# A transformer layer on eight cores: order of the x loads and warming products, output projection by halves of heads, down product by banks

## The chip, the cores and the metric

One Trainium2 chip, eight cores of it, each of which computes one eighth of the output positions. The metric is the device time of the slowest core in microseconds (us); lower is better. Engines in the profile: PE is TensorE (PEld its weight loads), DVE is VectorE, ACT is ScalarE, POOL is GpSimd, SP is SyncE, which here only issues transfers and waits.

## What is computed

The input x is 2 x 512 x 512 in float32. Attention has 32 query heads and 8 key and value heads of 16, rotary embedding and a causal mask; the feed-forward part has 1376 inner columns, weights that are -s, 0 or +s, and is truncated to int8 twice.

```
x = x + layernorm(attention(layernorm(x)) @ Wo.T)
g, u = layernorm(x) / 128 @ w_gate.T, layernorm(x) / 128 @ w_up.T
inter = trunc(clip(silu(g) * u * 128, -128, 127)).astype(int8)
down = inter @ w_down.T
x = x + layernorm(trunc(clip(down * 128, -128, 127)).astype(int8))
```

## The kernel before

Four cores share a batch; each takes every fourth position (128 of 512) as queries, in an order that puts its own positions first in each of four blocks of 128 (x[:, t, :], t = 0 to 3), and computes keys and values of all 512. Each engine runs one list of instructions in order; semaphores tie them. The order is written out by hand.

**Loads.** SP issues x0, the identity and mask, x1, wk, the rotary tables, wq, wv, then gate and up weights by chunk (gu0, own, gu1, wo, gu2, gu3) and, when the first weights are used up, wd, which takes their place in memory. ACT issues x2 and x3 from its own queue before anything else.

**Start.** VectorE and ScalarE normalise each block of x (statistics line 510, root 354, normalised at 506); TensorE transposes it (line 717) and ScalarE copies it out (358). `keep_warm` (line 765) issues products of zeros that nobody reads, WARM_LOAD[t] of them ahead of block t. After wk has landed come the key projections (722), then queries and values. Keys and queries are rotated by VectorE (535 to 538) and written as a high half, rounded to the matmul format, and the rest, stacked side by side (`high_stacked`, line 370; 339, 545), transposed and copied out as kT and qT (384, 551, 391).

**Weights in two parts.** Gate, up and down weights are used as a rounded high part (guh, wdh) and the remainder (gul, wdl). `high(name)` on ScalarE (line 377) makes guh a slice at a time, between its other steps in the order written in SCALAR; it waits for the transfer of the whole chunk. GpSimd makes gul of chunks 0 and 1 (346), VectorE that of chunks 2 and 3 (629) and both parts of wd (611, 613).

**Attention.** For each pair of key heads TensorE computes scores for the row maxima (`max_unit`, 813), VectorE reduces them, the maxima come back as extra rows of qT (866, 430), TensorE computes the scores transposed (834), ScalarE exponentiates (436), and `times_v` multiplies with v by halves of the heads (848). ATTENTION is TensorE's order of these steps. After a half's last product ("O") ScalarE copies the sums (`pv_sb`, 441), TensorE transposes them back to positions, VectorE divides by the sums of the exponentials into `o_nat` (619, 621). Then TensorE transposes o_nat, ScalarE copies `oT` (446) and TensorE multiplies with wo in two column halves (890). VectorE's statistics of each (638) and the normalisation follow; ten more warming products cover it.

**Feed-forward.** x2, transposed and in two parts, meets gate and up weights in four chunks of 384, 384, 352 and 256 columns, 24 products each (910). ScalarE takes silu (470), VectorE multiplies and truncates (683 to 693), TensorE transposes the int8 values as floats (717), ScalarE copies them (461), and the down product (927) adds each block of 128 rows with wdh and wdl into one bank of 512 columns. At the end VectorE truncates it, in four steps that read the bank (669, 670) and two subtractions (675), takes statistics and normalises in two column halves, which SP and ACT store.

## Time and profile before

| | us |
|---|---|
| median of 3 runs | 99.27 (98.64 to 100.22) |
| profiled execution, device time | 99.39 |
| its span, slowest core (core 3), first to last instruction | 97.3 |
| spans of the eight cores | 94.1 to 97.3 |
| TensorE busy on core 3 | 83.3 (86%) |
| VectorE busy | 69.0 (71%) |
| ScalarE busy | 48.9 (50%) |
| GpSimd busy | 29.4 (30%) |

The time of a run is the device time; the span leaves out what lies before the first and behind the last instruction. Busy shares are averages over stages that have different limits.

### The profile page before, as it was taken

The numbers are of one execution on the slowest core, as the hardware profiler recorded it, in microseconds if no ns is written. First come the engines' busy times: TensorE is split into PE (matmuls) and PEld (weight loads), VectorE is DVE, ScalarE is ACT, GpSimd is POOL, SyncE is SP. The second block draws the span as 40 slices with busy tenths as digits, with TensorE's granted clock in tenths as the row PEclk, the third lists the DMA queues.
The fourth block names the chain that finished last, engine by engine and source line by source line (L and its number), as shares of the span: only waits on it lengthen the run. The fifth ranks groups of instructions, "written<-read, shape, count | busy, mean of one in ns | idle before, by whom it ended". The sixth has DMA issues, their size and how long they took to land.

```text
span 97.3 us, 1489 instructions; the slowest of 8 cores (94.1 to 97.3 us)
## 1 busy us (share of the span) xinstructions
PE 83.3 (86%) x536; PEld 62.4 (64%) x536; DVE 69.0 (71%) x172; ACT 48.9 (50%) x86; POOL 29.4 (30%) x43
## 2 busy tenths in 40 slices
PE   4935999999899999999997968998999999998100
PEld 1304379999888768675375424863999998985000
DVE  4238913579975897878999977979998457170791
ACT  3201424356787859997769856952722222171010
POOL 7901086356006467969297000000000000000000
PEclk9997599999999999999999999999999999999975
DMA  1989999999999999840000000000000000000003
GB/s 13 234 254 330 278 333 308 330 343 327 340 347 339 366 303 315 287 177 0 0 0 0 7 0 0 0 0 0 0 0 0 7 0 0 0 0 0 0 0 111
DMA packets 2599, 13.02 MB, mean 134 GB/s; under 512 B 288, under 2 KB 800, under 8 KB 1696
## 3 DMA queue, kind: packets, MB, share of 16 engines
q1 hardware_dynamic: 2160, 12.27, 39.2%
q10 hardware_dynamic: 432, 0.66, 2.4%
q8 instruction: 4, 0.07, 0.2%
q14 instruction: 3, 0.02, 0.1%
HBM read 12.66 MB, written 0.26 MB: 133 GB/s over the span
## 4 chain that ended last, share of the span: by engine, by line
PE 69%; DVE 13%; ACT 6%; DMA 6%; issue 3%; DVEq 0%; ACTq 0%
PE ps L910 16%; PE ps L722 9%; PE ps L717 7%; PE ps L813 6%; PE ps L834 6%; DMA x<-x 6%; PE ps L927 6%; PE ps L848 5%; PE ps L765 4%; PE ps L890 4%; PE ps L815 2%; PE ps L866 2%; ACT probs L436 2%; PE ps L837 2%; DVE kT L551 1%
## 5 line engine op out<-in xcount | busy, mean ns | idle before, releaser
L346 POOL TENSOR_TENSOR gul<-gu_raw,guh 128x256 fp32r<-128x256 f32 x24 | 19.6, 845 | 12.2 <-ACT guh L377 12.2
L765 PE MATMUL ps<-warm 128*128 128x512 bf16 x39 | 12.5, 480 | 1.3 <-POOL warm L314 1.3
L436 ACT ACTIVATE probs<-ps 128x384 f32<-128x384 f32 (+1 forms) x24 | 11.8, 531 | 3.4 <-PE ps L837 3.2
L834 PE MATMUL ps<-qT,kT 128*128 128x256 f32 (+2 forms) x32 | 11.7, 410 | 0.0
L813 PE MATMUL ps<-kT,qT 128*128 128x256 f32 (+2 forms) x32 | 11.4, 406 | 0.0
L587 DVE TENSOR_REDUCE mx<-ps 128x1 f32<-128x512 f32 (+1 forms) x16 | 9.5, 619 | 2.3 <-PE ps L815 2.1
L765 PEld LDWEIGHTS ps<-warm 128*128 128x128 bf16 x39 | 4.6, 121 | 7.4 <-issue 4.3
L354 ACT ACTIVATE sd<-mv,epsc 128x1 f32<-128x1 f32 x7 | 2.1, 294 | 13.1 <-DVE mv L499 13.1
L834 PEld LDWEIGHTS ps<-qT,kT 128*128 128x128 f32 x32 | 6.3, 196 | 2.8 <-ACT probs L436 1.5
L613 DVE TENSOR_TENSOR wdl<-wd_raw,wdh 128x1536 fp32r<-128x1536 f32 (+1 forms) x4 | 7.3, 1831 | 0.1
L815 PE MATMUL ps<-maskb,identb 128*128 128x128 bf16 x32 | 7.4, 230 | 0.0
L837 PE MATMUL ps<-identb,maskb 128*128 128x128 bf16 x32 | 7.4, 230 | 0.0
L683 DVE SCALAR_TENSOR_TENSOR f_y<-ps,rstd,f_y 128x192 f32<-128x192 f32 (+2 forms) x8 | 2.8, 391 | 6.1 <-PE ps L910 6.1
L377 ACT ACTIVATE guh<-gu_raw 128x768 fp32r<-128x768 f32 x8 | 6.7, 842 | 0.0
L813 PEld LDWEIGHTS ps<-kT,qT 128*128 128x128 f32 x32 | 6.4, 199 | 0.0
L910 PE MATMUL ps<-gul,x2h 128*128 128x384 f32 (+2 forms) x32 | 6.3, 319 | 0.0
L848 PE MATMUL ps<-probs,vone 128*32 128x512 f32 (+3 forms) x64 | 5.6, 442 | 0.6 <-ACT probs L436 0.6
L470 ACT ACTIVATE f_y<-ps,gate_scale 128x384 f32<-128x384 f32 (+2 forms) x4 | 2.2, 548 | 7.3 <-PE ps L910 7.3
L629 DVE TENSOR_TENSOR gul<-gu_raw,guh_late 128x704 fp32r<-128x704 f32 (+1 forms) x8 | 5.8, 783 | 0.0
L535 DVE TENSOR_TENSOR rope_sum<-ps,tab 128x256 f32<-128x256 f32 x4 | 1.7, 424 | 5.5 <-PE ps L722 5.4
L377 ACT ACTIVATE guh_late<-gu_raw 128x704 fp32r<-128x704 f32 (+1 forms) x8 | 5.3, 708 | 0.0
L910 PEld LDWEIGHTS ps<-gul,x2h 128*128 128x128 f32 x32 | 5.3, 189 | 0.0
(107 smaller groups left out, 181.2 us busy)
## 6 DMA issues: line engine op xcount, KB each, us to landing
gu_raw<-gu SPq DMA_DIRECT2D x2, 1536.0 KB, 16.1
wd_raw<-wd SPq DMA_DIRECT2D x1, 2816.0 KB, 12.3
gu_raw<-gu SPq DMA_DIRECT2D x1, 1408.0 KB, 24.5
wq<-wq SPq DMA_DIRECT2D x1, 1024.0 KB, 9.9
wo_raw<-wo SPq DMA_DIRECT2D x1, 1024.0 KB, 21.2
gu_raw<-gu SPq DMA_DIRECT2D x1, 1024.0 KB, 26.8
x<-x SPq DMA_DIRECT2D x2, 256.0 KB, 6.1
x<-x ACTq DMA_DIRECT2D x2, 256.0 KB, 6.0
```

Source lines behind the costliest of these rows:

```text
L346: ins = pool.tensor_tensor(lo[:, cols], raw[:, cols], hi[:, cols], ALU.subtract)
L377: act.activation(hi, raw, ACT.Copy).then_inc(w_hi[name], 1)
L436: act.activation(probs[half][:, 2 * pair + e, o:end], ps[:, S_BANK[n % len(S_BANK)], 0:end - o], ACT.Exp, scale=float(SCALE)).then_inc(exp ...
L587: dve.tensor_reduce(m[:, qb, e:e + 1], src[:, 0:(qb + 1) * P], AX.X, ALU.max, negate=True).then_inc(max_read, 1)
L722: ins = pe.matmul(where, lhs(k), w[:, k, cols], start=(k == 0), stop=(k == KD - 1))
L765: pe.matmul(bank(WARM_BANK), warm[:, 0:P], warm[:, :], start=True, stop=True)
L813: pe.matmul(ps[:, k, o:o + n], qT[:, j, qb * P:(qb + 1) * P], kT[:, j, e, 0:n], start=True, stop=False, skip_group_check=True)
L815: ins = pe.matmul(ps[:, k, o + qb * P:o + (qb + 1) * P], identb[:, :], maskb[:, :], start=False, stop=True, skip_group_check=True)
L834: pe.matmul(ps[:, k, o:o + S - first], kT[:, j, e, kb * P:(kb + 1) * P], qT[:, j, first:S], start=True, stop=False, skip_group_check=True)
L837: ins = pe.matmul(ps[:, k, o:o + P], maskb[:, :], identb[:, :], start=False, stop=True, skip_group_check=True)
L848: ins = pe.matmul(ps[2 * HD * i:2 * HD * (i + 1), PV_BANK, kb * P:S], vone[:, kb, g, :], probs_of(half, kb)[:, i, :], start=(kb == 0), sto ...
L910: ins = pe.matmul(ps[:, GU_BANK[c % 2][which], 0:CHUNKS[c]], a[:, k, :], gu_at(w, c, k, which), start=(n == 0 and k == 0), stop=(n == 2 an ...
```

## The change

- All four x blocks are issued by SP, in the order x0, identity and mask, x1, x2, wk, x3, tables. The warming products are 17 ahead of x0's transposes and 4 ahead of x1's, where they were 11 and 13.
- The output projection is summed by halves of the heads. o_nat of a half holds its 64 columns twice, so that a transpose gives them on partitions 0 to 63 and 64 to 127; the copy takes two of the four query heads of a group from either half of the partitions, and a product still has 128 rows. The first half's transposes stand on TensorE between the last two products with v, its products around the second half's transposes ("W", 0, 0 and "W", 0, 1). Of the second half's copy ScalarE makes one part and VectorE the other.
- VectorE splits wd0 and wd1 where it did, wd2 after chunk 0 and wd3 after chunk 1 of the feed-forward part. The low parts gu20 to gu23 come earlier than before.
- The down product goes to two banks of 256 columns; in the last chunk all products of the first bank come first. VectorE's cut of each bank follows; ScalarE computes the sign from the bank with its Sign function, and one VectorE instruction combines the two where four steps and two subtractions stood.

```diff
-WO_BANK, O_BANK, OT_BANK, X2_BANK, DN_BANK = (3, 4), (1, 2), 5, (6, 7), 6
+WO_BANK, O_BANK, OT_BANK, X2_BANK, DN_BANK = (3, 4), (1, 2), (5, 6), (6, 7), (6, 1)
-WARM_LOAD, WARM_WO, WARM_NORM = (11, 13, 0, 0), (3, 2), 10
+WARM_LOAD, WARM_WO, WARM_NORM = (17, 4, 0, 0), 2, 10
...
-ATTENTION += [("V", 1, i) for i in (1, 2, 3)]
-ATTENTION += [("O", 1)]
+ATTENTION += [("V", 1, 1), ("V", 1, 2), ("OT", 0), ("V", 1, 3), ("W", 0, 0), ("O", 1), ("W", 0, 1)]
...
-WD_WHEN = (("wd0", "wd1"), ("wd2",), ("wd3",))
...
-SCALAR += [("O", 1)]
+SCALAR += [("OT", 0), ("O", 1)]
...
+        def oT_parts(half, part):
+
+            rows, heads = slice(SLOT * part, SLOT * (part + 1)), slice(2 * part, 2 * part + 2)
+            src = bank(OT_BANK[half]).rearrange("p (b h q) -> p b h q", b=TB, h=G)[rows, :, heads, :]
+            return oT[half][rows, :, :].rearrange("p h (b q) -> p b h q", b=TB), src
...
             sp.dma_start(x[:, 1, :], x_in[1]).then_inc(x_loaded[1], 16)
+            sp.dma_start(x[:, 2, :], x_in[2]).then_inc(x_loaded[2], 16)
             sp.dma_start(wk[:, :, :], wk_in).then_inc(wk_loaded, 16)
+            sp.dma_start(x[:, 3, :], x_in[3]).then_inc(x_loaded[3], 16)
...
-            for t in (2, 3):
-                act.dma_start(x[:, t, :], x_in[t]).then_inc(x_loaded[t], 16)
...
+            def copy_oT(half, parts):
+                act.wait_ge(ot_psum, half + 1)
+                for part in parts:
+                    dst, src = oT_parts(half, part)
+                    act.activation(dst, src, ACT.Copy).then_inc(ot_copied[half], 1)
...
+                elif step[0] == "OT":
+                    copy_oT(0, (0, 1))
 
             for name in GU_LATE[LATE_ALONG:KD]:
                 high(name)
-            act.wait_ge(ot_psum, 1)
-            act.activation(by_head(oT), by_block(bank(OT_BANK)), ACT.Copy).then_inc(ot_copied, 1)
+            copy_oT(1, (0,))
...
             copy_qT2(len(CHUNKS) - 1)
+            for i, cols in enumerate(WIDE):
+
+                act.wait_ge(last_cut, i + 1)
+                act.activation(last["sign"][:, cols], ps[:, DN_BANK[i], 0:D // 2], ACT.Sign).then_inc(last_sign, 1)
             root(LN3)
...
+            for half in range(2):
+                for name in (("wd0", "wd1"), ("gu20", "gu21"))[half]:
+                    (low if half else split_wd)(name)
+                t4 = bank(O_BANK[half]).rearrange("p (b e d) -> p b e d", b=TB, d=2 * HD)
+                dve.wait_ge(pvt_psum, half + 1)
+                link(dve.reciprocal(rden[half][:, :, :], t4[:, :, :, HD]))
+                shape = [P, TB, HALF, HD]
+                for part in range(2):
+                    dst = o_nat[half][:, :, part, :].rearrange("p b (e d) -> p b e d", d=HD)
+                    dve.tensor_tensor(dst, t4[:, :, :, 0:HD], rden[half][:, :, :].unsqueeze(3).broadcast_to(shape),
+                                      ALU.mult).then_inc(o_ready, 1)
+            dve.wait_ge(ot_psum, 2)
+            dst, src = oT_parts(1, 1)
+            dve.tensor_copy(dst, src).then_inc(ot_copied[1], 1)
+            low("gu22")
...
                     if n == LN1 and i == 0:
-                        low("gu22")
+                        low("gu23")
...
-            for name in GU_LATE[3:]:
+            for name in GU_LATE[KD:]:
                 low(name)
...
+                if c < 2:
+                    split_wd(f"wd{2 + c}")
+
+            for i, cols in enumerate(WIDE):
+                dve.wait_ge(down_psum, i + 1)
+                dve.tensor_scalar(last["cut"][:, cols], ps[:, DN_BANK[i], 0:D // 2].bitcast(I32), CUT, None,
+                                  ALU.bitwise_and).then_inc(last_cut, 1)
+            rounded = []
+            for i, cols in enumerate(WIDE):
+                dve.wait_ge(last_cut, i + 1)
+                dve.wait_ge(last_sign, i + 1)
+                rounded.append((dve_step, step(dve.scalar_tensor_tensor(
+                    out=last["q"][:, cols], in0=last["sign"][:, cols], scalar=-HALF_LESS,
+                    in1=last["cut"][:, cols].bitcast(F32), op0=ALU.mult, op1=ALU.add))))
...
+            def o_transposes(half):
+
+                pe.wait_ge(exp_done, NPAIR * SU)
+                pe.wait_ge(o_ready, 2 * (half + 1))
+                for b in range(TB):
+                    ins = pe.transpose(ps[:, OT_BANK[half], b * P:(b + 1) * P],
+                                       o_nat[half][:, b, :, :].rearrange("p c n -> p (c n)"), identf)
+                ins.then_inc(ot_psum, 1)
+
+            def output(half, cols):
+
+                if cols == 0:
+                    pe.wait_ge(ot_copied[half], 2)
+                    if half == 0:
+                        pe.wait_ge(w_loaded["wo"], 16)
+                        pe.wait_ge(max_read, NPAIR * PU)
+                for h in range(G // 2):
+                    ins = pe.matmul(ps[:, WO_BANK[cols], 0:D // 2], oT[half][:, h, :],
+                                    wo_raw[:, half, h, WIDE[cols]], start=(half == 0 and h == 0),
+                                    stop=(half == 1 and h == G // 2 - 1), skip_group_check=True)
+                if half == 1:
+                    ins.then_inc(wo_psum, 1)
...
-            pe.wait_ge(exp_done, NPAIR * SU)
             pe.wait_ge(mt_copied, NPAIR)
-            keep_warm(WARM_WO[0])
-            pe.wait_ge(o_ready, 2)
-            transposes(OT_BANK, [o_nat[:, b, :] for b in range(TB)], ot_psum)
-            keep_warm(WARM_WO[1])
...
+            o_transposes(1)
+            keep_warm(WARM_WO)
+            for cols in range(2):
+                output(1, cols)
...
+            def down_product(i, half):
+                m = BLOCKS[i][1]
+                for w in (wdh, wdl):
+                    ins = pe.matmul(ps[:, DN_BANK[half], 0:D // 2], qT2[0:m, i, :], w[0:m, i, WIDE[half]],
+                                    start=(i == 0 and w is wdh), stop=(i == NBLK - 1 and w is wdl))
+                return ins
...
+            def last_down():
+                pe.wait_ge(qt2_copied, len(CHUNKS))
+                for half in range(2):
+                    for i in range(BLK0[-2], NBLK):
+                        ins = down_product(i, half)
+                    ins.then_inc(down_psum, 1)
```

## Rows read from the trace of the kernel before

**Rows 1.** The spans of two of the eight cores.
```profile
core 0: 94.2 us, clock 0.983
core 3: 97.3 us, clock 0.965
```

**Rows 2.** The chain that ended last, core 3: start, us, what.
```profile
0.75 5.39 DMA x<-x
...
9.34 4.18 PE ps L765 x13
...
16.18 0.44 PE ps L717 x4
...
61.03 3.71 PE ps L890 x16
...
82.62 2.88 PE ps L910 x24
...
85.82 2.77 PE ps L927 x12
...
92.62 0.67 DVE stats L638 x2
```

**Rows 3.** Stretches of core 3, then of core 1; PEclk is the granted clock.
```profile
5.76:8.40 2.64, 0.00 (x1) 0.03 (x1) 1.59 (x4) 0.29 (x1) 0.52 (x2) 1.00 1.00 292
...
8.53:11.94 3.41, 3.41 (x11) 1.60 (x11) 3.34 (x12) 1.37 (x4) 0.00 (x0) 0.51 0.99 301
...
5.76:7.42 1.66, 0.02 (x1) 0.01 (x1) 1.04 (x4) 0.29 (x1) 0.44 (x2) 1.00 1.01 253
```

**Rows 4.** Timeline of core 3, start to first score product.
```profile
1.33 4.43 PE L765 MATMUL ps<-warm 128*128 128x512 bf16 x11 [1.33 <-POOL warm L314]
...
2.10 0.43 SPq L290 DMA_DIRECT2D wk<-wk  x1
...
22.29 0.63 ACT L370 ACTIVATE q<-rope_sum 128x512 fp32r<-128x512 f32 x1 [1.12 <-DVE rope_sum L538]
...
27.06 0.49 PE L813 MATMUL ps<-kT,qT 128*128 128x512 f32 x1
```

**Rows 5.** The page: DMA share in 40 slices of 2.43 us, one DMA.
```profile
DMA  1989999999999999840000000000000000000003
...
wk<-wk SPq DMA_DIRECT2D x1, 256.0 KB, 6.9
```

**Rows 6.** Timelines of core 0, then core 1: ACT's first conversion.
```profile
18.00 0.84 ACT L377 ACTIVATE guh<-gu_raw 128x768 fp32r<-128x768 f32 x1 [0.52 <-DMA gu_raw<-gu]
...
19.07 0.84 ACT L377 ACTIVATE guh<-gu_raw 128x768 fp32r<-128x768 f32 x1 [0.47 <-DMA gu_raw<-gu]
```

**Rows 7.** Timeline of core 3 from the last scores to the end.
```profile
47.86 0.95 DVE L611 CAST wdh<-wd_raw 128x1536 fp32r<-128x1536 f32 x1
...
55.84 1.51 PE L848 MATMUL ps<-probs,vone 128*32 128x384 f32 x24
...
59.11 0.42 DVE L621 TENSOR_TENSOR o_nat<-ps,rden 128x256 f32<-128x256 f32 x1
...
60.28 0.60 ACT L446 ACTIVATE oT<-ps 128x512 f32<-128x512 f32 x1 [0.92 <-PE ps L717]
...
63.38 0.87 DVE L629 TENSOR_TENSOR gul<-gu_raw,guh_late 128x704 fp32r<-128x704 f32 x1
...
76.84 0.74 DVE L683 SCALAR_TENSOR_TENSOR f_y<-ps,rstd,f_y 128x192 f32<-128x192 f32 x2 [1.80 <-PE ps L910]
...
90.53 0.42 DVE L669 TENSOR_SCALAR last_cut<-ps 128x256 int32<-128x256 int32 x1 [3.11 <-PE ps L927]
```

**Rows 8.** Groups of core 3, two windows: count, busy us, mean ns, idle before.
```profile
L613 DVE TENSOR_TENSOR wdl<-wd_raw,wdh 128x1536 fp32r<-128x1536 f32 x3 | 6.1, 2033 | 0.1
...
L453 ACT ACTIVATE x2h<-ps 128x256 fp32r<-128x256 f32 x2 | 0.8, 384 | 1.8 <-PE ps L717 1.8
...
L474 ACT ACT_TABLE_LOAD x1 | 1.3, 1283 | 0.0
```

More of the change, by code:

```diff
@@ L58 @@
 SIGN = -2147483648
-HALF_BITS = int(np.array([0.5 - 2.0 ** -12], np.float32).view(np.int32)[0])
+HALF_LESS = 0.5 - 2.0 ** -12
+HALF_BITS = int(np.array([HALF_LESS], np.float32).view(np.int32)[0])
 SCALE = 1.0 / np.sqrt(HD)
@@ L147, in layer_kernel @@
         assert e <= probs_end
-        wo_raw, _ = place("wo_raw", [P, G, D], F32)
+        wo_raw, _ = place("wo_raw", [P, 2, G // 2, D], F32)
         a_probs = at[0]
@@ L152, in layer_kernel @@
         q3, _ = place("q3", [P, NH, SLOT], F32R)
-        oT, _ = place("oT", [P, S], F32)
+        oT = [place(f"oT{i}", [P, 2, P], F32)[0] for i in range(2)]
         probs1, e = place("probs1", [P, HALF, PROB0[TB]], F32, a_probs)
@@ L160, in layer_kernel @@
         last = {}
-        for k, dt in (("cut", I32), ("half", I32), ("q", I8)):
+        for k, dt in (("cut", I32), ("sign", F32), ("q", I8)):
             last[k], e = place(f"last_{k}", [P, D], dt, e)
@@ L179, in layer_kernel @@
         pv_sb = [place(f"pv_sb{i}", [P, S], F32)[0] for i in range(2)]
-        o_nat, _ = place("o_nat", [P, TB, NKV * HD], F32)
+        o_nat = [place(f"o_nat{i}", [P, TB, 2, HALF * HD], F32)[0] for i in range(2)]
         own, _ = place("own", [P, D], F32)
@@ L225, in layer_kernel @@
         o_ready = sem("o_ready")
-        ot_psum, ot_copied = sem("ot_psum"), sem("ot_copied")
+        ot_psum, ot_copied = sem("ot_psum"), [sem(f"ot_copied{i}") for i in range(2)]
         w_hi = {w: sem(f"{w}_hi") for w in GU_EARLY + GU_LATE + WD_SPLIT}
@@ L299, in _ @@
                 if c == 1:
[L300 removed]
+                    sp.dma_start(wo_raw[:, :, :, :], wo_in).then_inc(w_loaded["wo"], 16)
             sp.wait_ge(q_psum, 2)
@@ L694, in _ @@
                                     f["q"][:, cols]).then_inc(interq_ready, 1)
-            dve.wait_ge(down_psum, 1)
-            split = [truncated(last, cols, ps[:, DN_BANK, cols]) for cols in WIDE]
-            rounded = [(dve_step, step(away_from_zero(last, cols, after))) for cols, after in zip(WIDE, split)]
+                if c < 2:
[11 more added lines that the diff above has]
+                    in1=last["cut"][:, cols].bitcast(F32), op0=ALU.mult, op1=ALU.add))))
             aggregate(LN3, 2, stats_halves(LN3, [last["q"][:, cols] for cols in WIDE], rounded))
@@ L871, in _ @@
                     times_v(*step[1:])
+                elif step[0] == "OT":
+                    o_transposes(step[1])
+                elif step[0] == "W":
+                    output(*step[1:])
                 else:
@@ L877, in _ @@
                     transposes(O_BANK[half], [pv_sb[half][:, b * P:(b + 1) * P] for b in range(TB)], pvt_psum)
-            pe.wait_ge(exp_done, NPAIR * SU)
             pe.wait_ge(mt_copied, NPAIR)
-            keep_warm(WARM_WO[0])
-            pe.wait_ge(o_ready, 2)
-            transposes(OT_BANK, [o_nat[:, b, :] for b in range(TB)], ot_psum)
-            keep_warm(WARM_WO[1])
-            pe.wait_ge(w_loaded["wo"], 16)
-            pe.wait_ge(ot_copied, 1)
-            for half, cols in enumerate(WIDE):
-                for h in range(G):
-                    ins = pe.matmul(ps[:, WO_BANK[half], 0:D // 2], oT[:, h * P:(h + 1) * P], wo_raw[:, h, cols],
-                                    start=(h == 0), stop=(h == G - 1))
-                ins.then_inc(wo_psum, 1)
+            o_transposes(1)
+            keep_warm(WARM_WO)
+            for cols in range(2):
+                output(1, cols)
             keep_warm(WARM_NORM)
@@ L924, in down @@
                         pe.wait_ge(w_lo[f"wd{WD_CUT.index(i)}"], 1)
-                    m = BLOCKS[i][1]
-                    for w in (wdh, wdl):
-                        ins = pe.matmul(bank(DN_BANK), qT2[0:m, i, :], w[0:m, i, :], start=(i == 0 and w is wdh),
-                                        stop=(i == NBLK - 1 and w is wdl))
-                return ins
+                    for half in range(2):
+                        down_product(i, half)
+            def last_down():
+                pe.wait_ge(qt2_copied, len(CHUNKS))
+                for half in range(2):
+                    for i in range(BLK0[-2], NBLK):
+                        ins = down_product(i, half)
+                    ins.then_inc(down_psum, 1)
             gate_up(0)
@@ L941, in _ @@
             q_transposes(3)
-            down(3).then_inc(down_psum, 1)
+            last_down()
 def rope_tables(pos):
```

32 lines of the change are left out of this document (6 added, 26 removed).

## The prediction, made before the changed kernel was run

> **What bounds the kernel now.** I read four views in this order: the cores, the chain of work that ended last, the start of the timeline with the granted clock, and the sections that the change rewrites.
>
> The cores end between 94.2 and 97.3 us after their first instruction [rows 1]. All run one program, so what sets the time is what makes core 3 late. The chain shows it [rows 2]: a load of x0 that lands at 6.14 (0.75 + 5.39), its four transposes once TensorE's idle time ends at 8.40 [rows 3], then 13 warming products for 4.18 us, and only then x1's transposes. The warming products stand on the path. The clock says why core 3 pays most [rows 3]: its first 11 products are over at 5.76 [rows 4], TensorE is idle for 2.64 us, and from 8.53 to 11.94 the granted clock is 0.51, the level of 1.2 GHz. Core 1 idles only 1.66 us at the same place and its clock stays at 1.00. After this stage the chain is TensorE from one section to the next, so what is won ahead of the first score product at 27.06 [rows 4] goes through to the end unless a transfer is late.
>
> **Part 1: loads and warming products (the large term).** x2 and x3 leave ACT's queue and come behind x1 and behind wk on SP's. The two queues share what the DMA engines move: they are over 90% busy from slice 3 to slice 17 of the page [rows 5], so x0, x1 and the key weights share bytes with x2 and x3 today. All four x blocks and wk have landed when wk has, 2.10 + 6.9 = 9.0 us [rows 4, 5], and the bytes ahead of that point are the same afterwards, only x3 is then the last of them. So x3 lands at about 9.0, x0 not later than its 6.14. From a landing to the transposes of that block core 3 needs 8.40 - 6.14 = 2.26 us, so x3's transposes can start by 11.3 where they start at 16.18 today [rows 2]; from there to the first score product are 10.88 us today, which puts it at 22.2 as far as x is concerned. TensorE's own work: 17 products from 1.33. The 11 of before took 4.43, 0.40 each; six more at 0.40 end at 8.2, at the pace of core 3's later ones (4.18 / 13 = 0.32, a mixture of both levels) at 7.7. Both ends meet x0's transposes, so the idle stretch ahead of the fall is gone. Four products instead of 13 then cost 4 x 0.32 = 1.3 us, or 0.9 to 1.6, ahead of x1's transposes: 1.3 + 0.4 after 8.40 is 10.1, and three blocks of work (0.44 for transposes and some 0.9 for keys each) would run ahead of 11.3 only by what they wait for x3.
>
> The new limit is another transfer. ACT converts guh's first slice (line 377) between its second and third stacked copy, in order, and waits for gu0: on core 0 it already sits idle for 0.52 us until gu0 lands at 18.00, on core 1 for 0.47 us until 19.07 [rows 6]. The change does not alter the bytes ahead of gu0. Behind the waiting conversion on ACT are the stacked copy of the queries, two copies of kT, another stacked copy, two more of kT, and the copy of qT for which TensorE's first score product waits. With a conversion of 0.84, copies of 0.63 [rows 4], kT pairs at most twice the 0.60 of a 512-element copy [rows 7] and one of 0.60 these are 0.84 + 0.63 + 1.2 + 0.63 + 1.2 + 0.60 = 5.1 us. That is without any overlap; with the kT pairs at 1.0 each, since they write half the partitions and two in a row overlap (my estimate), it is 4.7, and I use 4.6 to 5.1. First score product: 19.07 + 4.6 = 23.7 at the least. The other bound is today's stretch from that stacked copy at 22.29 to 27.06, which is 4.77 with its waits for VectorE inside: 19.07 + 0.84 + 4.77 = 24.7. I take 23.8, near the lower, because the waits inside come from the rotation of the second query half, which follows TensorE, and TensorE is then ahead. Gain on core 3: 27.06 - 23.8 = **3.3 us**, bounds 2.4 to 3.5. Core 0 gains only some 0.7 there, as it waited for gu0 already: 94.2 becomes 93.5 before the other parts. The cores close up.
>
> The DMA page of the Trainium skill ("DMA: Bandwidth & Descriptors", Issuing engines are not separate DMA queues) says that queues of several engines interleave on the same 16 engines and that issuing from several saves only sequencer time. Read alone, that speaks against the move: two issues of 0.43 [rows 4] come onto SP ahead of wq and nothing is won. By it the x blocks still land in another order, which is all that the sum above uses.
>
> **What is hidden of part 1.** SP issues two more DMAs, 0.9 us, ahead of wq and gu0. The queue holds many us of unfinished work then, so I count nothing; if it did run dry, gu0 would be 0.9 later and the gain 0.9 less. wd lands when the DMA slices stop, in slice 19, about 44 to 46 us [rows 5]; VectorE takes wd0 at 47.86 [rows 7], 20.8 after the first score product, so at 44.6 afterwards. That is nothing to 1 us late. Behind it are wd0, wd1 (3.0 each, part 3) and the first half's normalisation of about 1.1: 47.86 + 6.0 + 1.1 = 55.0 of the old clock, where TensorE now wants its result at 57. So 2 us are to spare.
>
> **Part 2: output projection by halves of heads.** Times are those of the old clock on core 3. (a) Four transposes of the first half now stand between the second and the third product with v: 0.44 us as four of this kind take [rows 2], ahead of 0.40 of the 1.51 that end at 57.35 [rows 7]. (b) ACT now makes two copies of 256 columns, 0.38 each [rows 8], ahead of the 0.60 of pv_sb, which starts at about 58.3 in place of 57.4. (c) TensorE's half product for the first column half waits for them and stands ahead of the last four transposes. A row of this product is 3.71 / 16 = 0.23 [rows 2], the quarter of it 0.93: from 58.4 to 59.3, where these transposes could start at 57.4 + 0.6 + 0.1 = 58.1 today. So +1.2. (d) VectorE writes o_nat twice: +0.42 [rows 7]. (e) The last copy is cut between ACT and VectorE: 0.40 for 0.60 [rows 7], -0.2. (f) Only half the output products are left behind it: -8 x 0.23 = -1.85. (g) The conversion of gu23, 0.87 us [rows 7], stands between the two statistics and was covered by 1.85 us of products; now 0.93 cover a statistic of 0.43 and 0.87: +0.4. Sum: 1.2 + 0.4 - 0.2 - 1.85 + 0.4 = **0.0 us**. Ends: -0.6 if (c) and (g) are hidden, +0.5 if the two copies take 0.6 each. What is late next in (b) is ACT: its four slices of chunk 3 follow the last copy, which ends 1.4 us later while the statistics don't, so they come close to the root of the first normalisation. VectorE subtracts the mean from two halves meanwhile; I count nothing, 0.3 at worst.
>
> **Part 3: wd2 and wd3 on VectorE inside the gate and up stage.** wd2 costs a cast of 0.95 and a subtraction of 2.03 [rows 7, 8], 3.0 us, behind chunk 0; wd3 is two thirds, 2.0. VectorE idles 1.80 us until 76.84 [rows 7], and one low half (0.87) less stands ahead of chunk 0. Chunk 1 then begins 3.0 - 1.8 - 0.87 = 0.3 us late, 1.2 without the last term. Its result is wanted when chunk 2's 24 products of 352 columns are through, 2.88 x 352 / 256 = 4.0 us [rows 2] after 76.84, at 80.8. VectorE's work on a chunk resembles its work from 90.53 to 92.62 [rows 2, 7], 2.1 us, say 2.5: 76.84 + 1.2 + 2.5 = 80.5. TensorE's products hide it. wd3 likewise. **0**, at worst +0.3.
>
> **Part 4: down product by banks, signs by ScalarE.** 256-column products take 2.88 / 24 = 0.120 each, 512-column ones 2.77 / 12 = 0.231 [rows 2]; 18 become 36 ahead of the last chunk: 18 x 0.009 = +0.16. The last chunk gives its first half after four of 0.12, so the first cut starts at 90.22 instead of 90.53 [rows 7]. Then: cut to 90.64, second cut 90.70 to 91.12; ACT's signs, one 256-column read each, 0.38 [rows 8], at 90.70 and 91.15, the second ends at 91.53; the last combination of some 0.45 ends near 92.0, and the statistics of the first half are beside it. Today the statistics follow at 92.62 [rows 2]. **-0.5 us** with the 0.16 inside, bounds -0.9 and 0.
>
> **Sum.** -3.3 + 0.0 + 0 - 0.5 = -3.8 us: core 3 ends at 93.5. The profiled execution took 99.39 with a span of 97.3, so 2.1 lie around it: 95.6. It is 0.12 above the median of 99.27; from the median the forecast is **95.5 us**.
>
> **Rivals.** (1) The start gains half: x3 or gu0 lands 2 us later than by bytes, for instance because one queue fetches more slowly than two at the very start. Then the first score product is at 25.8 and the time 97.6. For it: in the first 2.4 us almost nothing moves [rows 5]. Against: the engines are busy from then on. 0.13. (2) Output projection or tail cost 1 us more than summed, by ACT's order of copies or the signs' waits: 96.5. 0.10. (3) Sign is not in ScalarE's loaded table. Then a load of 1.28 us [rows 8] comes behind the first cut and moves both signs: the tail costs +0.8 instead of -0.5, and the load of the root's table falls beside the last combination: 96.8. For it: Sqrt's table is loaded before the last copy and no row shows a Sign. Against: Copy runs under both tables without a load. The page "ScalarE: Activation LUTs" of the Trainium skill (Table sets: the hidden batching unit) says that cheap functions are in every set as filler and names relu, copy, identity and abs; by it Sign, if it counts as cheap, costs no load. 0.08. (4) The slower side: the clock. The 13 products also kept TensorE busy while VectorE normalised. Now TensorE waits between blocks for x1, x2 and x3, and an idle stretch like the 2.64 us of core 3 [rows 3] would bring the lower level down on real work. One stretch of 3.41 us at half costs 1.7, of which gu0 hides over one, as x alone would allow 22.2. The new kernel is slower than the old one once more than 7.6 us run at half; four stretches, from the first transposes through the projections, would cost 6.8: 102.3. Against: the gaps I find are 1.2 us at most. 0.04.
>
> **Chances.** Forecast 0.62 (94.8 to 96.3), rivals as given, 0.03 for what I have not seen. The range takes in the first bound on the good side and rivals 2, 3 and most of 1: 94.5 to 97.9. A difference under 2% is about what a measurement of this kernel can't tell from none. That is 97.3: faster 0.81, same 0.14, slower 0.05.
>
> **What would show it.** Right: the 17 products run into x0's transposes and the granted clock is 1.00 from 2 us to the end stage on every core; ACT's first conversion idles for gu0 on all cores at 18 to 19.1; first score products at 23 to 24; the cores' spans within 1 us of each other; from the last product with v to the last statistic about 7.8 us as before; VectorE over 90% busy beside chunks 1 and 2 with no TensorE wait for it. Wrong: a clock near 0.5 after 8 us, x3 landing after 10.5, an extra table load behind the first cut, or TensorE waiting for the first half's copies for more than 1 us.

## The result, and the profile after

The changed kernel takes 96.26 us (median of 4 runs, 96.23 to 96.74) against 99.44 for the kernel before beside it (4 runs, 98.64 to 100.22): a ratio of 0.972, 95% interval 0.965 to 0.979. The forecast was 95.5 in a range of 94.5 to 97.9. Ratios, here and below, are taken over undisturbed executions alone, while a median covers all executions of a kernel. The profiled execution took 96.25 with a span of 94.2 on its slowest core, again 2.1 around the span; it is set against the 99.39 and 97.3 of before [rows 1].

First the cores, all eight of them.

```profile
core 0: 93.1 us, clock 0.983
core 1: 93.9 us, clock 0.972
core 2: 94.2 us, clock 0.985
core 3: 94.0 us, clock 0.988
core 4: 93.5 us, clock 0.974
core 5: 93.1 us, clock 0.981
core 6: 93.6 us, clock 0.988
core 7: 93.3 us, clock 0.976
```

They lie within 1.1 us where before they lay within 3.2. Core 0 won 1.1 us, core 3, which set the time before, 3.3.

The start of core 2 from its timeline (start, us, engine, line, tiles, in brackets the idle time before and what ended it), answering to [rows 2, 4].

```profile
1.33 6.14 PE L782 MATMUL ps<-warm 128*128 128x512 bf16 x17 [1.33 <-POOL warm L313]
...
3.71 0.69 DVE L518 BATCH_NORM_STATS2 stats<-x 128x6 f32<-128x512 f32 x1 [0.71 <-DMA x<-x]
...
7.30 0.60 PE L734 MATMUL ps<-tab,x 128*128 128x128 f32 x4
7.74 1.03 PE L782 MATMUL ps<-warm 128*128 128x512 bf16 x4
...
9.43 0.66 PE L734 MATMUL ps<-tab,x 128*128 128x128 f32 x4 [0.67 <-DVE x L514]
...
10.87 0.61 PE L734 MATMUL ps<-tab,x 128*128 128x128 f32 x4
...
12.20 0.60 PE L734 MATMUL ps<-tab,x 128*128 128x128 f32 x4
```

The same core in stretches: PE, PEld, DVE, ACT and POOL busy with their counts, then granted clock, DMA share and GB/s, answering to [rows 3].

```profile
6.00:8.00 2.00, 2.00 (x13) 1.20 (x12) 0.87 (x2) 0.00 (x0) 0.00 (x0) 1.00 1.01 296
8.00:12.00 4.00, 3.33 (x27) 2.70 (x26) 3.33 (x11) 2.34 (x6) 0.50 (x1) 1.00 1.06 331
```

x0 is there at 3.7 us where core 3 had it at 6.1, the 17 products run up to its transposes without a gap, and the stretch that ran at the lower level of 1.2 GHz on core 3 of before runs at 1.00; the granted clock is 1.00 there on all eight cores. x1, x2 and x3 are transposed at 9.43, 10.87 and 12.20; the last of these stood at 16.18 before [rows 2].

What takes over shows in ScalarE's first conversion on core 2, then core 5 (the extremes of the eight), and behind it the first score product of core 2; it answers to [rows 4, 6].

```profile
19.66 0.84 ACT L376 ACTIVATE guh<-gu_raw 128x768 fp32r<-128x768 f32 x1 [2.74 <-DMA gu_raw<-gu]
...
18.57 0.84 ACT L376 ACTIVATE guh<-gu_raw 128x768 fp32r<-128x768 f32 x1 [2.05 <-DMA gu_raw<-gu]
...
24.00 0.50 PE L830 MATMUL ps<-kT,qT 128*128 128x512 f32 x1 [0.31 <-ACT qT L390]
```

Every core now sits idle 2.0 to 2.7 us for gu0, and the chain of core 2 opens with that transfer, as one piece of 14.68 us:

```profile
4.96 14.68 DMA gu_raw<-gu
...
20.41 0.45 ACT q L369
```

The output projection of core 2, answering to [rows 7]: first half's transposes, two copies and half product, then the second half, with the two statistics and the conversion between them.

```profile
54.00 0.66 PE L875 MATMUL ps<-tab,o_nat 128*128 128x128 f32 x4
...
54.59 0.42 PE L865 MATMUL ps<-probs,vone 128*32 128x128 f32 x8
54.70 0.78 ACT L424 ACTIVATE oT<-ps 64x256 f32<-64x256 f32 x2 [1.32 <-PE ps L875]
55.50 0.60 ACT L444 ACTIVATE pv_sb<-ps 128x512 f32<-128x512 f32 x1
...
55.53 1.13 PE L887 MATMUL ps<-wo_raw,oT 128*128 128x256 f32 x4 [0.51 <-ACT oT L424]
...
59.48 2.00 PE L887 MATMUL ps<-wo_raw,oT 128*128 128x256 f32 x8
60.64 0.43 DVE L645 BATCH_NORM_STATS2 stats<-ps 128x6 f32<-128x256 f32 x1 [0.30 <-PE ps L887]
...
60.99 0.87 DVE L618 TENSOR_TENSOR gul<-gu_raw,guh_late 128x704 fp32r<-128x704 f32 x1
...
61.78 0.42 DVE L645 BATCH_NORM_STATS2 stats<-ps 128x6 f32<-128x256 f32 x1
```

The split of wd2 between the chunks ahead of it and behind it, and the end, both of core 2.

```profile
69.69 0.74 DVE L690 SCALAR_TENSOR_TENSOR f_y<-ps,rstd,f_y 128x192 f32<-128x192 f32 x2 [0.64 <-PE ps L946]
...
71.90 0.96 DVE L622 CAST wdh<-wd_raw 128x1536 fp32r<-128x1536 f32 x1
72.89 1.76 DVE L618 TENSOR_TENSOR wdl<-wd_raw,wdh 128x1536 fp32r<-128x1536 f32 x1
...
74.57 0.73 DVE L690 SCALAR_TENSOR_TENSOR f_y<-ps,rstd,f_y 128x192 f32<-128x192 f32 x2
```

```profile
83.42 1.28 ACT L478 ACT_TABLE_LOAD   x1
...
87.23 0.89 DVE L707 TENSOR_SCALAR last_cut<-ps 128x256 int32<-128x256 int32 x2 [2.75 <-PE ps L959]
...
87.68 0.85 ACT L483 ACTIVATE last_sign<-ps 128x256 f32<-128x256 f32 x2 [1.29 <-DVE last_cut L707]
88.18 0.88 DVE L713 SCALAR_TENSOR_TENSOR last_q<-last_sign,last_cut 128x256 int8<-128x256 f32 x2
88.98 0.74 DVE L645 BATCH_NORM_STATS2 stats<-last_q 128x6 f32<-128x256 int8 x2
```

The last table load stands at 83.42, for the root, and the signs run behind it without one of their own.

Cut into seven stretches, the slowest core of each profile stands like this (us; each row runs from where the one above ends, and the first gate and up product comes at 68.10 before and at 65.11 after).

```
stretch                                             core 3 before   core 2 after   difference
start to first score product                             27.06          24.00        -3.06
to first gate and up product                             41.04          41.11        +0.07
to the last chunk's first down product                   21.18          21.33        +0.15
to the first cut                                          1.25           0.79        -0.46
to the statistics                                         2.00           1.75        -0.25
to SyncE's output store                                   2.26           2.37        +0.11
to the end                                                2.54           2.84        +0.30
```

The sum is -3.14, and nearly all of it is the first row.

### The profile page after: what moved, and what is told of

It reads as the page before. It is cut to its first block, busy times and chain, and to the rows that moved or that the text cites. A ratio compares the mean times of both kernels' runs of the same rounds, so it can differ in the third digit from the quotient of the medians.

```text
span 94.2 us, 1535 instructions; the slowest of 8 cores (93.1 to 94.2 us)
## 1 busy us (share of the span) xinstructions
PE 82.0 (87%) x555; PEld 62.9 (67%) x556; DVE 70.0 (74%) x173; ACT 49.7 (53%) x90; POOL 29.6 (31%) x43
## 4 chain that ended last, share of the span: by engine, by line
PE 55%; DMA 16%; DVE 9%; ACT 9%; SPq 4%; issue 3%; DVEq 0%; ACTq 0%
PE ps L946 16%; DMA gu_raw<-gu 16%; PE ps L830 7%; PE ps L851 6%; PE ps L959 6%; PE ps L865 5%; PE ps L734 3%; PE ps L887 2%; PE ps L832 2%; PE ps L906 2%; ACT kT L383 2%; PE ps L739 2%; ACT probs L439 2%; PE ps L854 2%; DVE stats L645 2%
## 5 line engine op out<-in xcount | busy, mean ns | idle before, releaser
L782 PE MATMUL ps<-warm 128*128 128x512 bf16 x32 | 9.9, 466 | 1.4 <-POOL warm L313 1.3
L782 PEld LDWEIGHTS ps<-warm 128*128 128x128 bf16 x33 | 3.7, 115 | 6.2 <-issue 3.0
L959 PE MATMUL ps<-wdh,qT 128*128 128x256 f32 (+1 forms) x22 | 5.7, 295 | 0.5 <-ACT qT L465 0.5
L333 POOL MEMSET kT<- 4x2048 f32 (+1 forms) x2 | 3.6, 1800 | 6.3 <-DVE x L514 6.3
L959 PE MATMUL ps<-wdl,qT 128*128 128x256 f32 (+1 forms) x22 | 5.4, 283 | 0.0
```

The costliest lines, as they stand in the source:

```text
L782: pe.matmul(bank(WARM_BANK), warm[:, 0:P], warm[:, :], start=True, stop=True)
L959: ins = pe.matmul(ps[:, DN_BANK[half], 0:D // 2], qT2[0:m, i, :], w[0:m, i, WIDE[half]], start=(i == 0 and w is wdh), stop=(i == NBLK - 1 ...
```

## The experiments

Each is compared with the kernel before on its own chip, where that takes 100.3 (first four), 100.2 (next four) and 101.4 us (last four). "Start", "middle" and "end" below are the stretches to the first score product, from there to the first gate and up product, and from there to the end. In the changed kernel's first profile they are 23.2 to 24.0, 41.1 and 28.8 to 29.2 over the eight cores, in that of before 23.5 to 27.1, 41.0 and 29.2 to 30.3.

### Part 1 alone, and its two halves

The old kernel with

```diff
-WARM_LOAD, WARM_WO, WARM_NORM = (11, 13, 0, 0), (3, 2), 10
+WARM_LOAD, WARM_WO, WARM_NORM = (17, 4, 0, 0), (3, 2), 10
...
             sp.dma_start(x[:, 1, :], x_in[1]).then_inc(x_loaded[1], 16)
+            sp.dma_start(x[:, 2, :], x_in[2]).then_inc(x_loaded[2], 16)
             sp.dma_start(wk[:, :, :], wk_in).then_inc(wk_loaded, 16)
+            sp.dma_start(x[:, 3, :], x_in[3]).then_inc(x_loaded[3], 16)
...
-            for t in (2, 3):
-                act.dma_start(x[:, t, :], x_in[t]).then_inc(x_loaded[t], 16)
```

> The kernel before with part 1 alone: the four x blocks from SP's queue, 17 and 4 warming products. Theory (the start gives everything, then gu0 bounds): first score product at 23.5 to 24.1 us on every core, time within 0.5 us of the changed kernel, 96.2 to 96.9. Rival (the output projection or the tail carry a share): 97.5 or more.

Measured: 98.81 us, ratio 0.987 (0.980 to 0.994). The start is 23.2 to 24.9 where I expected 23.5 to 24.1, the middle 41.0, but the end is 30.1 to 31.0, and the time is 2 us above what I expected.

With the first hunk alone (warming products):

> The kernel before with 17 and 4 warming products in place of 11 and 13; x2 and x3 stay on ACT's queue. Theory (gu0 is the bound once the products are off the path, whatever the order of x): x1's transposes near 10.2 us on a late core, granted clock 1.00 throughout, first score product about 24, time 96.3 to 97.2. Rival (the order of x matters as much): x0 lands as late as before and the gain is under 1.5 us, 98 or more.

Measured: 98.90 us, ratio 0.981 (0.966 to 0.995). In its profiled execution, of 100.1 us, the start is 24.1 to 25.9, the middle 41.0 to 41.1 and the end 30.1 to 31.1.

With the other two alone (loads):

> The kernel before with all x blocks from SP's queue; 11 and 13 warming products as before. Theory: x0 lands near 3.7 us, so there is no idle stretch behind the 11 products, the 13 run at 0.23 us each and end at 9.2 to 9.8; gu0 bounds again and the time is 96.3 to 97.2, so that either half of part 1 gives nearly the whole. Rival (the count of products matters as much): 98 or more.

Measured: 98.72 us, ratio 0.987 (0.979 to 0.994), start 23.6 to 24.2, end 30.3 to 31.4.

The loads alone take the late cores away: x0 is there at 3.6 to 4.3 us, 11 warming products reach nearly to its transposes, and every core waits 2.0 to 2.7 us for gu0. With the warming products alone x0 still lands at 3.9 to 5.7 us; on seven cores the first score product comes by 25.4, but core 5 idles 2.38 us ahead of x1's transposes, its granted clock is 0.50 from 11.4 to 14.8, and its first score product comes at 25.9. The gains don't add, since with the loads moved it is gu0 that sets the start. And none of the three brings what its start is worth. The loss is behind everything that I had costed, in the last store. The DMA issues of the slowest core (KB, then us from issue to landing), before (core 3) and with part 1 alone (core 6):

```profile
out<-own SPq DMA_DIRECT2D x1, 128.0 KB, 1.8
out<-own ACTq DMA_DIRECT2D x1, 128.0 KB, 1.8
```

```profile
out<-own SPq DMA_DIRECT2D x1, 128.0 KB, 1.8
out<-own ACTq DMA_DIRECT2D x1, 128.0 KB, 3.5
```

The packets show what lies there. The page counts three packets, 0.02 MB, of a queue that fetches instructions (q14), and the third, of 8 KB, lies at the end. Its place, from the packet records (all eight cores, us):

```
kernel                            fetch starts, after      it takes       store's issue to
                                  the last store's issue                  SyncE going on
before                             1.34 to 1.50            0.31 to 0.68     1.77 to 2.80
part 1 alone                       1.30 to 1.69            0.31 to 1.14     2.67 to 3.59
warming products alone             1.33 to 1.55            0.42 to 1.32     2.67 to 3.65
loads alone                        1.32 to 1.67            0.31 to 1.68     2.79 to 3.97
changed kernel                    -0.27 to 0.05            0.31 to 0.57     1.78 to 2.19
changed, no warming               -0.30 to -0.19           0.34 to 0.55     1.80 to 2.05
```

A store's data packets end some 1.42 us behind its issue when nothing is in the way. Behind them come its 4-byte packets to the semaphore, and on part 1's core 0 the last of these starts at 94.63, where the fetch that began at 93.53 took 1.10 and the data were through by 93.4. In the kernel before, only cores 2 and 4 take 2.8, and core 3 takes 1.77.

So it is not the place alone. The last store ends with 16 of these 4-byte packets, and SyncE waits for all of them. Over the 14 profiles of this document, 112 cores:

```
                        cores   15th packet    16th packet     16th, after the     store's issue to
                                starts by      starts          fetch's end         SyncE going on
fetch not in the way     70       1.45          1.40 to 1.45         -               1.77 to 2.19
fetch in the way         42       1.45          1.75 to 3.10    0.00 to 0.13         2.67 to 3.97
```

On each of the 42 it is one packet of the sixteen that starts only when the fetch is over. They are all cores with the late fetch but six: cores 0, 1, 3, 5, 6 and 7 of the kernel before, where all 16 packets are through although the fetch starts at the same place. Why those six are spared, and no core of the other five kernels with a late fetch, is open.

### No warming products in the changed kernel

```diff
-WARM_LOAD, WARM_WO, WARM_NORM = (17, 4, 0, 0), 2, 10
+WARM_LOAD, WARM_WO, WARM_NORM = (0, 0, 0, 0), 2, 10
```

> The changed kernel with no warming products at all ahead of x0 and x1. Theory: the first transposes and the key projections run at the lower level of the clock, real work is 1 to 3.5 us later, of which gu0 hides about one; 96.8 to 98.8. The slower rival of the prediction (lower level through the projections): 100 or more. If warming products at the start are worth nothing: 96.3.

Measured: 98.58 us, ratio 0.982 (0.970 to 0.995); start 24.5 to 26.5, middle 41.1, end 28.8 to 29.1. Against the changed kernel's first profile, on another chip, the warming products are worth 1.0 to 3.0 us of start, core by core, though they do nothing but keep TensorE busy. Core 4 shows how: its first transposes and key products, then a stretch with the clock's record.

```profile
5.89 1.08 PE L734 MATMUL ps<-tab,x 128*128 128x128 f32 x4 [5.89 <-DVE x L514]
9.89 1.12 PE L734 MATMUL ps<-tab,x 128*128 128x128 f32 x4 [2.91 <-DVE x L514]
10.80 1.92 PE L739 MATMUL ps<-wk,xT 128*128 128x128 f32 x8
```

```profile
10.00:12.00 2.00, 2.00 (x10) 2.00 (x11) 1.75 (x6) 1.10 (x3) 0.15 (x1) 1.00 0.93 284
```

Four transposes take 1.08 to 1.12 where the changed kernel takes 0.60, eight key products 1.92 where it takes 1.06 to 1.11, although the granted clock reads 1.00. That is the pace of the lower level: where the record does read 0.50, on core 5 of the kernel with the warming products alone, the same work takes 1.06 and 1.84.

### The changed kernel again, and its last vector work undone

> The changed kernel on this chip, for comparison with its variants. Against the kernel before about 0.97, first score products at 23.2 to 24.0 us, 41.1 us from there to the first gate and up product, 28.8 to 29.2 from that one to the end. If the last store is spared by where an instruction fetch falls, the fetch at its end starts again at 91 to 92 us, not behind the store's issue by 1.6 us or more.

Measured: 96.10 us, ratio 0.962 (0.955 to 0.969); start 23.4 to 24.0, middle 41.1, end 28.8 to 28.9; the fetch starts 0.24 to 0.30 ahead of the last store's issue.

The changed kernel with

```diff
-                act.activation(last["sign"][:, cols], ps[:, DN_BANK[i], 0:D // 2], ACT.Sign).then_inc(last_sign, 1)
...
+                split.append(truncated(last, cols, ps[:, DN_BANK[i], 0:D // 2]))
+            rounded = [(dve_step, step(away_from_zero(last, cols, after))) for cols, after in zip(WIDE, split)]
```

in place of the cut, sign and combination:

> The changed kernel with the end of the old one's vector work: each half of the last chunk is truncated by VectorE alone with the old sequence (cut, half with the sign, addition), no signs on ScalarE; the product by banks stays. By the steps of the tail alone the end comes 0.5 to 0.7 us later (last down product to statistics 3.2 instead of 2.5), so about 0.7 us more than the changed kernel. By the rival, that part of the gain came from an 8 KB instruction fetch which no longer lies across the last store, it can be 1 to 2 us more if the fetch falls into the store again, or 0.7 if it doesn't; the landing time of the last store (1.8 us, or 2.7 to 4.0) says which.

Measured: 96.33 us, ratio 0.965 (0.958 to 0.973), end 29.0 to 29.4. In its trace the gain of the signs is 0.25 us, not 0.5 to 0.7 (the two times, 0.23 apart, can't be told from each other); I had counted in the gain of the banks, which this kernel keeps. Its core 3:

```profile
86.98 0.42 DVE L672 TENSOR_SCALAR last_cut<-ps 128x256 int32<-128x256 int32 x1 [2.75 <-PE ps L949]
...
88.99 0.74 DVE L641 BATCH_NORM_STATS2 stats<-last_q 128x6 f32<-128x256 int8 x2
```

From the first cut to the statistics are 2.01 us, as before, against 1.75 with signs. The idle time ahead of the cut stays at 2.75, 3.11 before [rows 7]: that is the banks.

### The output projection undone

The changed kernel with the old order of this stage, in its core

```diff
-ATTENTION += [("V", 1, 1), ("V", 1, 2), ("OT", 0), ("V", 1, 3), ("W", 0, 0), ("O", 1), ("W", 0, 1)]
+ATTENTION += [("V", 1, 1), ("V", 1, 2), ("V", 1, 3), ("O", 1)]
...
-SCALAR += [("OT", 0), ("O", 1)]
+SCALAR += [("O", 1)]
```

and the old transposes, copy and 16 products behind it:

> The changed kernel with the output projection of the old one: all transposes of the heads' outputs after the last product with v, one copy of 512 columns, 16 products at the end. My sum for this part was 0.0 us with bounds of -0.6 and +0.5, and 41.0 against 41.1 us from first score product to first gate and up product agree with it: this kernel within 0.3 us of the changed one, 40.7 to 41.4 for that stretch. The rival is that the splitting of wd3 and wd2 elsewhere cost what the halves won: then the stretch is 0.5 us or more longer here.

Measured: 97.19 us, ratio 0.973 (0.966 to 0.981). The middle is 41.0, as expected, and yet the kernel is 1.1 us slower than the changed one: its end is 29.6 to 30.1. The stage that was changed is over 25 us earlier. The last store's landing says it again, core 2:

```profile
out<-own ACTq DMA_DIRECT2D x1, 128.0 KB, 3.1
```

The fetch starts 1.36 to 1.63 behind that store's issue. What goes with its place over all kernels so far is the number of VectorE's recorded instructions (waits counted, which the page leaves out): 188 here, in the kernel before and in part 1 alone and its halves, 191 in the changed kernel, with no warming and with the old tail. ScalarE's numbers (107 and 105 with a late fetch, 109 and 107 with an early one) and TensorE's do not part them.

### gu0's first conversion later

```diff
             high_stacked(1)
-            high("gu00")
             high_stacked(2)
...
             act.preload_act_table(ACT.Exp)
+            high("gu00")
             high("gu01")
```

> The changed kernel with ScalarE's conversion of gu0's first slice moved behind the copy of qT that the second scores need, so that nothing ahead of the first score product waits for gu0. If that transfer sets the first score product, as forecast, it comes at 22.2 to 23.0 on every core instead of 23.2 to 24.0, the idle 2 to 2.7 us ahead of the conversion are gone, and the time falls by 0.7 to 1.3 us. By the rival that x and the projections are the bound themselves, the first score product stays within 0.3 us and nothing is won.

Measured: 96.26 us, ratio 0.962 (0.955 to 0.969). The first score product comes at 22.3 to 23.3 instead of 23.4 to 24.0, so gu0 did set it. Nothing is won: the middle is 41.9 to 42.0. Core 1:

```profile
25.46 1.58 ACT L376 ACTIVATE guh<-gu_raw 128x768 fp32r<-128x768 f32 x2
...
26.95 0.58 ACT L390 ACTIVATE qT<-ps 128x512 fp32r<-128x512 f32 x1
...
28.03 0.42 DVE L598 TENSOR_REDUCE mx<-ps 128x1 f32<-128x256 f32 x1 [0.82 <-PE ps L832]
```

The conversion's 0.84 us now stands ahead of the third copy of qT, VectorE's maxima wait for it, and TensorE idles 0.9 us for what VectorE makes of them, up to 29.94. The wait has moved, not gone: the rival, that gu0 wasn't the bound, fell, and the 0.7 to 1.3 us that my own theory had promised did not come either.

### Four instructions more on VectorE, or on ScalarE

Part 1 alone, with a tile `pad` of four columns and

```diff
+            for i in range(4):
+                dve.memset(pad[:, i:i + 1], 0.0)
```

> The old kernel with part 1, and four tiny fills of unused columns at the head of VectorE's program, done while it waits for x0. Theory: with part 1 alone the last store (ScalarE's) takes 1.9 to 2.7 us from its issue to its last packet instead of 1.42, because an 8 KB instruction fetch lies across it, and the place of that fetch goes with the length of VectorE's program: 188 recorded instructions have it 1.3 to 1.7 us behind the store's issue, 191 have it 0.25 ahead. Then it is ahead of the issue here, the store takes 1.42 to 1.45, from the first gate and up product to the end are 29.0 to 29.3 us instead of 30.1 to 31.4, and the time falls by 1.0 to 1.8 us against part 1 alone: a ratio of 0.970 to 0.975 to the kernel before. By the rival (another engine's fetch, or only length of data) nothing moves: 0.987.

```diff
+            for i in range(4):
+                act.activation(pad[:, i:i + 1], epsc[:, 0:1], ACT.Copy)
```

> The same with four tiny copies on ScalarE instead, where it waits for the first variance. If the fetch is VectorE's, this one changes nothing: fetch 1.3 to 1.7 us behind the store's issue, 30 to 31.4 us to the end, a ratio of about 0.987. If it is ScalarE's, it moves here and not with VectorE's four, and the ratio is 0.970 to 0.975.

Measured: with VectorE's four 99.55 us, a ratio of 0.967 (0.954 to 0.979); with ScalarE's four 98.64 us, 0.979 (0.970 to 0.988). The intervals overlap; what the traces show does not. Packet records again, with the end:

```
kernel                            fetch starts after      store's issue to    first gate/up
                                  the last store's issue   SyncE going on      product to end
part 1, four more on ScalarE       1.19 to 1.66             2.72 to 3.46       30.1 to 30.9
part 1, four more on VectorE      -0.69 to -0.42            1.80 to 2.16       29.2 to 29.6
old projection, four on VectorE   -0.69 to -0.40            1.78 to 2.01       28.7 to 28.9
```

The last row is the kernel with the old output projection and the same four fills:

> The changed kernel with the old output projection, and four tiny fills more on VectorE. The old projection alone came out 1.0 us slower than the changed kernel although the stretch to the first gate and up product was 41.0 against 41.1 us; the difference lay behind the last product, in the store. If it was the fetch alone, this kernel is within 0.3 us of the changed one (ratio 0.96 to 0.965 on this chip), 28.8 to 29.1 us from the first gate and up product to the end. If the old projection is slower by itself, the ratio stays at 0.973.

Measured: 96.70 us, ratio 0.960 (0.951 to 0.969), middle 41.0 to 41.1. So in the stretch that it changes the old projection costs what the new one does, and the 1.1 us between them were the place of a fetch. That the fetch goes with VectorE's program is shown by what moves it; which of VectorE's instructions asks for it is not.

### A faster order

The changed kernel with

```diff
-ATTENTION += [("V", 1, 1), ("V", 1, 2), ("OT", 0), ("V", 1, 3), ("W", 0, 0), ("O", 1), ("W", 0, 1)]
+ATTENTION += [("V", 1, 1), ("OT", 0), ("V", 1, 2), ("V", 1, 3), ("W", 0, 0), ("O", 1), ("W", 0, 1)]
...
-                pe.wait_ge(exp_done, NPAIR * SU)
+                pe.wait_ge(exp_done, NPAIR * SU - 1 + half)
...
-                    if n == LN1 and i == 0:
-                        low("gu23")
...
-            for name in GU_LATE[KD:]:
+            for name in GU_LATE[3:]:
```

> A version meant to beat the changed kernel. The first half's output transposes stand one product with v earlier, where the timeline has TensorE idle before its copies, and the low half of gu23 leaves the place between the two statistics for the stretch behind the normalisation. Estimate from the timeline of the changed kernel: the two copies of oT start up to 0.5 us earlier and the product that waits 0.52 us for them no longer does, and the second statistic starts up to 0.3 us earlier: 40.3 to 40.8 us instead of 41.1 from first score product to first gate and up product, 0.3 to 0.8 us in all. The rival: ScalarE's order is then the bound (pv_sb and the copy of the second half follow the exponentials), and nothing moves.

Measured: 96.39 us, ratio 0.956 (0.948 to 0.965). The middle is 40.5 on every core, 0.6 shorter and within the 40.3 to 40.8 expected, with the end unchanged. Its core 1, one window:

```profile
53.91 0.66 PE L873 MATMUL ps<-tab,o_nat 128*128 128x128 f32 x4
...
61.42 0.43 DVE L645 BATCH_NORM_STATS2 stats<-ps 128x6 f32<-128x256 f32 x1 [0.43 <-PE ps L885]
```

Its time can't be told from the changed kernel's 0.962 on another chip: the starts drawn here were 23.5 to 25.4. The 0.6 us are in the trace, not in the clocked time. The slowest core, 6, shows what the start, which is the changed kernel's own, can still meet:

```profile
10.21 0.66 PE L732 MATMUL ps<-tab,x 128*128 128x128 f32 x4 [2.27 <-DVE x L514]
...
12.08 1.06 PE L732 MATMUL ps<-tab,x 128*128 128x128 f32 x4
```

It idles 2.27 us ahead of x1's transposes, and from 12 to 14 us its granted clock is 0.50, the lower level. Core 3 of part 1 with VectorE's four did the same after 2.37 us.

## Why the prediction held, and where it was off

**What bounds the kernel: right.** The late cores were late by x0, the gap and the clock, and in the changed kernel's profile they went with them. The loads alone are enough for that, which I had not weighed. The slower rival's mechanism is rare and not gone: the gaps were to be 1.2 us at most, and over the ten profiles with part 1's loads and its 17 and 4 products, 80 cores, two had gaps of 2.27 and 2.37 us and fell to the lower level, with first score products at 25.4.

**Part 1, -3.3 forecast, -3.06 measured.** gu0 as the new limit was right on all eight cores, and so was its price, by two small errors against each other: the conversion starts at up to 19.66 instead of 19.07, and from the conversion to the first score product are 4.34 us on core 2 and up to 4.7 on others, where I summed 4.6 to 5.1 (the shortened sum gave 4.7, and I went on with 4.6). That they cancelled is luck. SyncE's two issues more, counted at nothing, are the term behind the first. On cores 0, 2, 4 and 6 gu0 is issued at 4.96 instead of 4.00 and lands 0.6 to 1.4 us later (core 0 converts at 18.58 instead of 18.00 [rows 6]); on the other four the issue moves by 0.05 to 0.40 and the landing by -0.6 to +0.3. This compares one profile with one, and no run separates the two issues from the rest. x3's transposes, by 11.3 in the forecast, start at 11.4 to 12.4; gu0 hid that, and with gu0 out of the way the first score product came at 22.3 to 23.3 where x alone was to allow 22.2. The DMA page of the Trainium skill ("DMA: Bandwidth & Descriptors", Issuing engines are not separate DMA queues) says that DMAs of several engines interleave on the same 16 engines and that issuing from several saves only sequencer time; read alone, it lets the move win nothing. Loads alone gave 0.987, and what they changed was the order of landing: x0's statistic starts at 3.6 to 4.3 us there and at 3.8 to 6.2 before.

**Part 2, 0.0 forecast, +0.07 measured with part 3,** and 41.0 to 41.1 for either projection. Its steps came as summed: 0.59 between the products with v (0.44 forecast), a wait of 0.51 of the half product for its copies, eight output products in 2.00 (1.85), and the second statistic behind the conversion of 0.87. The stretch named as a sign, from the last product with v to the last statistic, is 7.2 us and not 7.8; that product ends 0.7 us later behind the first score product instead, so the sum holds and the sign was drawn in the wrong place.

**Part 3, nothing forecast, nothing seen.** Chunk 1 starts 9.46 us behind the first gate and up product instead of 8.74: 0.7 late where I had 0.3. The term that failed is the low half less ahead of chunk 0, which gave VectorE 0.64 us of waiting for TensorE and not an earlier start. TensorE's products hid it.

**Part 4, -0.5 forecast;** from the first down product of the last chunk's stretch back, -0.46 for the banks, -0.25 for the signs and +0.15 for narrower products (+0.16 forecast) make -0.56 up to the statistics. The rival of the table load fell: none behind the first cut. The Trainium skill ("ScalarE: Activation LUTs", Table sets: the hidden batching unit) calls cheap functions filler of every set, and the row at 87.68 agrees for Sign under the root's table.

**What I had not in the sum** lies behind the statistics: +0.41 on the slowest core. 0.11 of it is one row: VectorE's last operation starts 0.29 to 0.31 us behind the start of the reciprocal in every kernel whose fetch comes between 0.30 ahead of the last store's issue and 0.05 behind it, and 0.19 to 0.20 in every kernel where it comes earlier or later; why is open. The other 0.30 is the store: 2.07 us to SyncE's next step on core 2, 1.77 on core 3 before, 1.78 on core 0 after. The sixteenth packet starts at 1.40 us here and at 1.41 on core 3 before, so the difference lies behind the packets, and its cause is open. Forecast 93.5 against 94.2 is this 0.4, and 0.2 of the first score product at 24.0 instead of 23.8.

**How far the fetch helped the result is open.** On the slowest core of the profile before it cost nothing, so that it has no part in -3.14. On cores 2 and 4 it cost 1.0 us, and in other executions of the kernel before such a core may have been the last.

## What to carry over

Start from the core that ends last and ask what a faster start will run into: here it was one transfer, and taking that out of the way only moved the wait. When a part of a change, tried alone, wins less than its own stretch of the trace shows, look behind the last instruction, at the landing of the last store, before blaming the part. Compare variants of a kernel only with the place of its last instruction fetch beside them; a few fills at the head of one program can be worth 1 us. Its place alone doesn't tell the cost: it was the same on cores that paid for it and on six that didn't.

## What the runs showed of the hardware

- An 8 KB instruction fetch at the end of the program that starts 1.2 to 1.7 us behind the last store's issue, when its packets are nearly through, can hold back one of the 16 packets that update the semaphore (on 42 of 48 cores it started 0.00 to 0.13 us after the fetch's end) and so lengthen the way from that issue to SyncE's next step from 1.8 to between 2.7 and 4.0 us (on six of the eight cores of before it cost 0.3 us or nothing). With the fetch ahead of the store or at its issue the way was 1.8 to 2.2 us. Its place goes with VectorE's program: four instructions more moved it by 1.7 to 2.4 us.
- TensorE took 1.08 to 1.12 us for four transposes that take 0.60 elsewhere, after idle stretches and without warming, while the record of its granted clock read 1.00; under a record of 0.50 they took 1.06. Here the record alone didn't show the slow pace.
- A split subtraction of 1536 columns took 1.76 us in the gate and up stage, 2.03 beside the attention [rows 8].
- ScalarE's Sign ran twice behind the load of the square root's table (83.42) without a load of its own, 0.85 us for both reads of 128x256.
